# Issuing TensorE's quads for two readers in pairs instead of by turns

**Trace summary.** The page is one execution under the profiler, slowest core; times in us unless marked ns, Lnnn a source line. Parts: engine busy times, 40 slices in busy tenths (PEclk is TensorE's granted clock), DMA queues, the critical chain, the costliest instruction groups (busy, mean ns, idle before and its releaser), DMA issues.

```text
span 901.8 us, 13313 instructions
## 1 busy us (share of the span) xinstructions
PE 852.0 (94%) x3452; PEld 645.2 (72%) x3452; DVE 751.7 (83%) x2296; ACT 658.4 (73%) x2199; POOL 723.6 (80%) x452
## 2 busy tenths in 40 slices
PE   0189999999999999999999999999999999999998
PEld 0047777777777777777777777777777777777863
DVE  2128999888998999888998989888999889889882
ACT  2167888777877787777777878777887778777832
POOL 6749988888888888888889888888887767787750
PEclk9999999999999999999999999999999999999999
DMA  7590342307330253306420163306411063300000
GB/s 185 119 195 4 80 107 49 73 4 160 73 74 4 55 108 73 74 3 142 92 65 12 33 130 73 74 4 129 103 46 30 19 140 71 72 0 1 1 1 0
DMA packets 42866, 60.43 MB, mean 67 GB/s; under 512 B 22564, under 2 KB 30084, under 8 KB 38693
## 3 DMA queue, kind: packets, MB, share of 16 engines
q1 hardware_dynamic: 38693, 57.47, 28.5%
q0 software_dynamic: 4096, 2.11, 1.7%
HBM read 56.39 MB, written 3.15 MB: 66 GB/s over the span
## 4 chain that ended last, share of the span: by engine, by line
PE 92%; POOL 2%; DMA 2%; SPq 1%; issue 1%; DVE 1%; ACT 1%
PE vec_sums L617 13%; PE vec_sums L618 13%; PE vec_sums L619 13%; PE act_sums L619 13%; PE act_sums L617 13%; PE act_sums L618 13%; PE ps L607 12%; POOL emb L230 2%; PE ps L611 1%; PE vec_sums L703 1%; DMA x_rows<-xt 1%; DMA x_shift<-x_rows 1%; DVE cur L535 1%; SPq L288 0%; PE ps L600 0%
## 5 line engine op out<-in xcount | busy, mean ns | idle before, releaser
L390 ACT ACTIVATE scaled<-act_sums,xs 128x128 f32<-128x128 f32 x2048 | 585.1, 370 | 173.2 <-PE act_sums L619 172.6
L535 DVE SCALAR_TENSOR_TENSOR cur<-vec_sums,xs,cur 128x128 f32<-128x128 f32 x1920 | 523.4, 344 | 36.6 <-PE vec_sums L619 35.2
L242 POOL TENSOR_TENSOR scaled<-scaled 128x1024 f32<-128x1024 f32 x192 | 460.9, 2400 | 103.2 <-ACT scaled L390 97.8
L617 PE MATMUL vec_sums<-w_lo,cur_hi 128*128 128x512 f32 x512 | 250.8, 490 | 0.4 <-DVE cur L535 0.4
L617 PE MATMUL act_sums<-w_lo,cur_hi 128*128 128x512 f32 x512 | 201.9, 394 | 2.7 <-DVE cur_lo L491 1.5
L618 PE MATMUL vec_sums<-w_hi,cur_hi 128*128 128x512 f32 x512 | 200.2, 391 | 0.0
L619 PE MATMUL vec_sums<-w_hi,cur_lo 128*128 128x512 f32 x512 | 200.1, 391 | 0.0
L619 PE MATMUL act_sums<-w_hi,cur_lo 128*128 128x512 f32 x512 | 200.0, 391 | 0.0
L618 PE MATMUL act_sums<-w_hi,cur_hi 128*128 128x512 f32 x512 | 199.7, 390 | 0.0
L230 POOL DMA_INDIRECT emb<-table,ids_sb x128 | 124.8, 975 | 34.6 <-issue 25.3
L607 PE MATMUL ps<-z,w 128*128 128x512 f32 x256 | 133.6, 605 | 15.3 <-DVE z L464 15.3
(11 more groups left out here) (62 smaller groups left out, 276.6 us busy)
## 6 DMA issues: line engine op xcount, KB each, us to landing
x_shift<-x_rows SPq DMA_DIRECT2D x128, 256.0 KB, 4.8
x_four<-x_rows SPq DMA_DIRECT2D x128, 64.0 KB, 3.8
x_shift<-x_rows SPq DMA_DIRECT2D x128, 64.0 KB, 4.8
x_rows<-xt SPq DMA_DIRECT2D x21, 128.0 KB
emb<-table,ids_sb POOLq DMA_INDIRECT x128, 2.7
scaled<-w SPq DMA_DIRECT2D x4, 512.0 KB, 7.0
wt<-W_top SPq DMA_DIRECT2D x2, 512.0 KB, 5.4
x_rows<-xt SPq DMA_DIRECT2D x3, 96.0 KB
```

What stands on the lines that cost most here:

```text
L242: nc.gpsimd.tensor_tensor(total, total, halves[:, n], ALU.add).then_inc(part_added, 1)
L390: last = nc.scalar.activation(scaled[:, p % 2, q, e % 2, i * MAPS:(i + 1) * MAPS], act_sums[:, j % ACT_BANKS, i * MAPS:(i + 1) * MAPS], AC ...
L535: nc.vector.scalar_tensor_tensor(out=cur1[:, c % 2, e, :], in0=vec_sums[:, unit % VEC_BANKS, i * MAPS:(i + 1) * MAPS], scalar=factor(c, QU ...
L617: nc.tensor.matmul(bank, hi, w1_lo[:, maps], start=True, stop=False)
```

**Old kernel.**

| what | value |
|---|---|
| median of 3 runs | 904.13 us |
| the profiled execution's own time | 903.62 us |
| its span | 901.8 us |
| PE busy | 852.0 us, 94% |
| DVE busy | 751.7 us, 83% |
| POOL busy | 723.6 us, 80% |
| ACT busy | 658.4 us, 73% |
| ACT idle before L390, behind PE | 172.6 us |
| DVE idle before L535, behind PE | 35.2 us |
| L607 layer-1 matmul, mean | 605 ns |
| share of PE in the chain that ended last | 92% |

**Reference program.**

```python
e = stack([tbl_f[ids[:, f]] for f in range(32)], axis=1)   # [512, 32 fields, 32 dims]
x0 = prev = e
for W in (filter_0, filter_1):                             # 1024 x 128 and 4096 x 128
    z = einsum('bhd,bmd->bhmd', x0, prev)                  # then (h m) joined
    prev = relu(einsum('bpd,pn->bnd', z, W[0]))            # 128 maps
    outs.append(prev)
z = sum(concatenate(outs, axis=1), axis=-1)                # [512, 256]
h = relu(concatenate([z, dense_ctx], axis=1) @ W_top1 + b_top1)   # 272 x 512
h = relu(h @ W_top2 + b_top2)                              # 512 x 256
y = h @ W_top3                                             # 256 x 1
```

**Modification.** In even slots TensorE issues two quads for VectorE, of the two blocks that VectorE works through together, and in odd slots two quads for ScalarE. LEAD goes from 13 to 12 units, in TensorE's and in ScalarE's program. The inserted matmuls, ScalarE's side jobs and the waits keep their slots.

```diff
-LEAD = 13
+LEAD = 12
...
                 for slot in range(SLOTS):
                     unit = SLOTS * a + slot
-                    if unit >= 0:
-                        quad_for_vec(unit)
-                    if 0 <= unit + LEAD < UNITS:
-                        quad_for_act(unit + LEAD)
+                    if slot % 2 == 0:
+                        for blk in range(2):
+                            if unit >= 0:
+                                quad_for_vec(unit + blk)
+                    else:
+                        for blk in range(2):
+                            if 0 <= unit + blk + LEAD < UNITS:
+                                quad_for_act(unit + blk + LEAD)
```

**After the run.** Run time went up by 0.76%.

The change made the kernel slower: 910.74 us median of seven runs (907.25 to 911.71), against 904.13 us of the kernel before, timed beside it (902.02 to 905.23). The ratio is 1.0076, with a 95% interval of 1.0065 to 1.0087. The profiled executions differ by a little more, since the one of the kernel after is the slowest of its seven: their own times are 911.71 and 903.62 us, their spans 909.9 and 901.8 us.

The account below looks back on a forecast made before the run. The prediction took TensorE, never idle, as the bound: 904 us plus 8 of stalls from ScalarE's side jobs between a pair's scalings, less 0.5 in the tail, gave about 911 us, range 903.5 to 919.

Parts of the forecast that it names:

- TensorE is the bound and the change can only add waits: Steady part: TensorE busy all 600 of 600 us at clock 1.00, matmuls unchanged in number and kind, so only waits can come.
- VectorE's earlier second quad: Steady part: VectorE gets its second quad 0.68 us earlier and loses only idle time that costs nothing.
- A pair without a side job fits: ScalarE's two banks: second quad scaled 3.04 us from the pair's start, weight load wanting its bank at 3.17, so no stall.
- The margin: Time left between ScalarE's end on a pair's second quad and the weight load wanting that bank: about 0.13 us.
- The relu copy at 0.14 us in each of 30 strips, 4 us: Slot 13: the copy holds ScalarE about 0.50 us against 0.13 plus 0.23 for the far matmul, stalling TensorE.
- when the bank is wanted: ScalarE's banks in twos: matmul wants the second bank at 3.40 us from the pair's start, its weight load 0.23 earlier.
- The transposed copies: ScalarE's seven transposed copies were to cost some 0.7 us in all.
- The factor copies at 0.16 us, 21 times, 3.4 us: Slots 1, 5 and 15: each copy between a pair's scalings loses 0.16 us; slot 9's is absorbed by first-layer matmuls.
- the size of the copy: ScalarE's factor copy, 405 ns long, was taken to hold ScalarE for about 0.29 us.
- The tail gives back 0.5 us: At the end, where VectorE drains, one quad less behind ScalarE's last one saves about 0.5 us.
- 8 us was forecast for the steady part: Steady part: relu copies 4 us, factor copies 3.4 and transposed copies some 0.7, together 8 us of added waits.

**Why the total was right and its terms were not.**

**The cause.** The loss is ScalarE's factor copies standing between the two scalings of a pair. With those copies alone moved behind the second scaling, and the order in twos and the lead of 12 kept, the kernel took 904.03 us (ratio to the kernel before 1.0003, 0.9988 to 1.0018; timed beside it, that took 903.54), where the changed kernel takes 910.74 and the kernel before 904.13. In twos, ScalarE gets both quads within 0.68 us and needs about 2.2 us for them, so whatever stands between the two scalings delays the release of the second of only two banks, and TensorE, which has no idle time, waits at that bank in the next pair, unless first-layer matmuls stand between, as they do behind one of the four copies.

**TensorE is the bound and the change can only add waits: right.** From 200 to 800 us the same 600 us of busy time hold 2,450 matmul records instead of 2,480. VectorE's earlier second quad was worth nothing, as forecast: in that window VectorE waited 58.7 us for TensorE's quads instead of 44.8.

**A pair without a side job fits: right.** The margin was put at 0.13 us. Pairs of eight activations in a row (2.17 us) are followed by 0.54 us of idle time of ScalarE, and TensorE's matmuls keep their distance of 0.23 us there.

**The relu copy at 0.14 us in each of 30 strips, 4 us: too large.** It cost 0.05 us, about 1.5 us in all; with it moved too, the plain strips went from 25.62 back to 25.56 us. The failed term is when the bank is wanted. It was taken at the weight load's normal place, 0.23 us ahead of the matmul. After a real wait the load starts 0.05 us after ScalarE's end (442.21 to 442.26) and the next load is already off 0.11 us later (442.37), where it is 0.23 otherwise, so a late load costs less than that place says. The transposed copies, put at 0.7 us in all, were too large as well: the strip with transposes lost 0.07 us, nearly all of it the relu copy's.

**The factor copies at 0.16 us, 21 times, 3.4 us: too small.** A tile of four strips lost 0.15 + 0.41 + 0.37 = 0.93 us to them, 6.5 us over seven tiles. The failed step is the size of the copy: it was taken as 0.29 us, its mean of 405 ns less an overlap with its neighbours. That holds for the first of the four copies alone: the scaling behind it starts 1.32 us after the scaling ahead of it (433.86 to 435.18, in the kernel after):

```profile
433.86 1.14 ACT L390 ACTIVATE scaled<-act_sums,xs 128x128 f32<-128x128 f32 x4 [0.61 <-PE act_sums L619]
434.88 0.40 ACT L375 COPY xs<-emb 64x256 f32<-64x256 f32 x1
435.18 1.13 ACT L390 ACTIVATE scaled<-act_sums,xs 128x128 f32<-128x128 f32 x4
```

Behind the other three it starts 1.60 us after it (439.47 to 441.07), against 1.01 with no copy between, so such a copy holds ScalarE for 0.59 us. It starts 0.02 us after the activation ahead has ended, and the one behind starts 0.02 us after it has ended. The trace of the kernel before had shown this already; a mean duration hid it:

```profile
437.31 1.15 ACT L390 ACTIVATE scaled<-act_sums,xs 128x128 f32<-128x128 f32 x4 [0.21 <-PE act_sums L619]
438.48 0.41 ACT L375 COPY xs<-emb 64x256 f32<-64x256 f32 x1
438.91 2.26 ACT L390 ACTIVATE scaled<-act_sums,xs 128x128 f32<-128x128 f32 x8
```

The Trainium skill, "ScalarE: Activation LUTs", section "What ACT_TABLE_LOAD costs", has back-to-back activations overlap by about 93 ns. The four scaling activations agree (1.14 us for four of 369 ns, 0.11 us of overlap each), and so does the first copy; the other three copies overlap with nothing, and the measurement decides.

**The tail gives back 0.5 us: right, and hidden in the profile by the clock.** What lies behind the last matmul of the far factor (at 836.78 us before, 843.79 after) took 65.0 us before and 66.1 after. The rows of TensorE in it, first before, then after, with the window of the second that shows the clock:

```profile
882.05 1.12 PE L639 MATMUL ps_four<-ctx_sb,wt_ctx 16*128 16x512 f32 x2 [0.36 <-DVE cur L535]
...
887.27 1.98 PE L698 MATMUL act_sums<-pooled,wt 128*128 128x512 f32 x4 [0.68 <-ACT pooled L446]
...
890.81 7.03 PE L703 MATMUL vec_sums<-h,wt 128*128 128x512 f32 x16
```

```profile
888.46 1.12 PE L639 MATMUL ps_four<-ctx_sb,wt_ctx 16*128 16x512 f32 x2 [0.35 <-DVE cur L535]
...
893.68 3.01 PE L702 MATMUL act_sums<-pooled,wt 128*128 128x512 f32 x4 [0.68 <-ACT pooled L446]
...
898.91 7.03 PE L707 MATMUL vec_sums<-h,wt 128*128 128x512 f32 x16
```

```profile
890.00:900.00 10.00, 8.90 (x29) 4.80 (x28) 2.44 (x5) 3.33 (x5) 0.00 (x0) 0.83 0.00 1
```

Up to where VectorE has drained its quads (L639) the tail is 0.60 us shorter, 44.67 us instead of 45.27. The matmuls that end the first dense layer then take 5.23 us to the start of the next layer's (893.68 to 898.91) instead of 3.54 (887.27 to 890.81), 1.69 us more: that is the stretch with a granted clock of 0.83, and it was 1.00 before. With the quads in twos and a lead of 13 the profiled execution had a clock of 1.00 there, and its tail took 64.4 us. Whether the change has a part in when the clock falls is open: it fell in the tail of the profiled executions of all four kernels with quads in twos and a lead of 12, and in that of none of the other three. It doesn't fall in every execution of them: of the seven runs of the changed kernel three had a mean clock of 1.000 and four of 0.998.

**The sum.** 8 us was forecast for the steady part and 8.19 was measured in the profile. That it came out so near was luck: the relu and transposed copies were put about 3 us too high, and the factor copies 3.1 us too low. The medians differ by 6.6 us.

**What was not foreseen: the lead.** The lead was not priced apart. By turns, going from 13 to 12 alone made the kernel 910.97 us, as slow as the whole change. By the trace that comes through GpSimd's adds falling on VectorE's SBUF operations: the one that subtracts for the far factor (L485) went from 962 to 2,850 ns, and VectorE's waits for TensorE's quads fell from 44.8 to 11.1 us, so it had little slack left. In twos the lead is free: 909.14 us with 13, 910.74 with 12, ratios 1.0073 and 1.0076. There VectorE's slack takes up a longer operation: with the lead of 13 that operation's mean was 1,349 ns, with 12 it was 735, and the tiles were equally long (103.86 and 103.92 us); with the relu copy moved as well it was 1,667 ns, and that kernel took 901.86 us, the least of all. So the two halves of the change don't add: the lead alone costs 7.4 us, the order alone 6.4, and both together 6.6.

**What to carry to other kernels.**

Where a producer without idle time feeds a consumer through two banks, issuing in bursts leaves the consumer's mean load as it is, but moves the slack behind the burst: put every side job of the consumer there, too. Here that left no loss that shows, of 6.6 us. A small shift of a software pipeline moves engines that aren't on the path against each other, so try its parts one at a time, in both orders. Price an operation between two others by the distance between the starts of its neighbours, not by its mean duration less a usual overlap.

**What the runs showed of the hardware.**

- ScalarE's overlap of neighbouring instructions is lost around some of them. A copy of 64 partitions and 256 columns that reads and writes from partition 0 held it for 0.31 us (1.32 less 1.01); the copies whose input, output or both start at partition 64 held it for 0.59 us. That the start partition is the reason fits all four copies of every tile looked at, and no run tried it by itself.
- A VectorE operation with its inputs and output in SBUF that meets a running GpSimd add waits for the end of it: 2.90 us where the same operation takes 0.68 at its shortest in the kernel before, ending 0.55 us behind the add. With the lead of 12 by turns, all 23 of them from 200 to 800 us took 2.71 to 2.90 us. VectorE's accumulations out of PSUM beside the same adds kept their length, 336 ns in the mean against 344 before. The Trainium skill, "SBUF — State Buffer", in "SBUF: two separate sides", describes the port pair that VectorE and GpSimd share as "an **exclusive lock**, not a bandwidth split"; this trace agrees.
- A weight load held back by a bank went 0.05 us after ScalarE's last activation on it had ended (442.21 to 442.26, 430.77 to 430.82).
- A short fall of the granted clock can outweigh a small gain: 0.83 from 890 to 900 us lengthened one stretch of matmuls by 1.69 us and hid the 0.60 us that the tail had gained.
